# FFN1 by half output blocks for all eight token tiles, its last block ahead of attention, and attention in six PSUM banks

## The diff under test

FFN1 now goes by 16 half blocks of 256 outputs. All eight tiles are open at once, two in each of four banks, and each piece of weights (now 8 chunks of 128 inputs by 256 outputs) passes all tiles in turn; `wring` has eight slots, two half blocks. A `gen` group stands after the second piece of a half block and one at its end (14 half blocks). `xpc`, the residual's pieces, grows from four to eight slots, loaded and stored as whole blocks of 512; the eviction is by 256 columns. The eighth block is computed ahead of attention like the others, with the last half block by tiles (`f1_last`), and its result goes through memory with the rest of the row. Row loads move from the queue of SyncE to that of GpSimd. Attention uses six banks rather than four, and the squares of a row come in two instructions of 2048 columns after its last addition, not in eight of 512 between the GELUs. FFN2 reads the same half pieces, interleaved into four slots of 8 chunks by 512 outputs. The number of bytes of weights is the same. Removed lines whose old code stands above are mostly left out.

```diff
-    w2t = at("w2t", W2R * 4096 + 512, BF16, 2, dyn)
-    w1t = at("w1t", 2 * 4096, BF16, 2, dyn + 41984)
-    mkt = at("mkt", 2 * ATW, F32, 4, dyn + 58368)
-    atst = at("atst", 2 * ATW, BF16, 2, dyn + 61568)
-    junk = at("junk", 512, BF16, 2, dyn + 63168)
-    xpc = at("xpc", XR * 512, F32, 4, dyn + 64192)
+    w1t = at("w1t", 2 * 4096, BF16, 2, dyn)
+    mkt = at("mkt", 2 * ATW, F32, 4, dyn + 16384)
+    atst = at("atst", 2 * ATW, BF16, 2, dyn + 19584)
+    xpc = at("xpc", NJ * 512, F32, 4, dyn + 32768)
+    hrow1 = at("hrow1", 2 * D, BF16, 2, dyn + 32768)
+    w2t = at("w2t", W2R * 4096 + 512, BF16, 2, dyn + 49152)
+    junk = at("junk", 512, BF16, 2, dyn + 91136)
+    scrap = at("scrap", 2048, BF16, 2, dyn + 90880)
...
             def x_load(ob, j):
-                n = ob * 8 + j
-                if n >= XR:
-                    sync.wait_ge(st_x1[n % XR], 16 * (n // XR))
-                    sync.wait_ge(ac_sq, n - XR + 1)
-                sync.dma_start(out=xpc[:, (n % XR) * 512:(n % XR) * 512 + 512],
+                if ob > 0:
+                    sync.wait_ge(st_x1[j], 16 * ob)
+                    sync.wait_ge(ac_sq1, 8 * (ob - 1) + j + 1)
+                else:
+                    sync.wait_ge(pe_tr, 4 * NJ)
+                sync.dma_start(out=xpc[:, j * 512:j * 512 + 512],
                                in_=xn[j * 128:(j + 1) * 128, ob * 512:(ob + 1) * 512]
...
+            for h in range(1, NH):
+                sz_load(h + 1)
+                q_load(4 * h + 4)
+                q_load(4 * h + 5)
+                if h == NH - 1:
+                    sz_load(17)
+                if h % 2 == 0:
+                    for j in range(NJ):
+                        x_load(h // 2, j)
+                q_load(4 * h + 6)
+                q_load(4 * h + 7)
...
+            def row_load(j, part):
+                lo, hi = ((0, 3584), (3584, D))[part]
+                g.wait_ge(st_x1[j], 16 * (7 + part))
+                g.dma_start(out=row[:, (j % 3) * D + lo:(j % 3) * D + hi],
+                            in_=x1_d[j * 128:(j + 1) * 128, lo:hi]).then_inc(row_ld[j % 3], 16)
+            row_load(0, 0)
+            row_load(1, 0)
+            row_load(0, 1)
+            row_load(1, 1)
+            for j in range(2, NJ):
+                if j == 2:
+                    g.wait_ge(ac_sq1, 64)
+                    for k in range(NJ):
+                        g.wait_ge(st_x1[k], 16 * 8)
+                else:
+                    g.wait_ge(st_x2[j % 3], 16 * (j // 3))
+                    g.wait_ge(ln_norm, LNS[3, j - 3] + 1)
+                    g.wait_ge(ac_sq3, 2 * (j - 2))
...
+            def f1_open(h, k):
+                if h > 0:
+                    t.wait_ge(dv_f1, f1_bank_count(h - 1, k))
+                ob = h // 2
+                q = 32 * (ob % 4)
+                o = (ob // 4) * 512 + (h % 2) * 256
+                t.matmul(psb[k][:].rearrange("p (a o) -> p a o", o=256), halves_bf[q:q + 1, :],
+                         fb_bf[q:q + 1, o:o + 256].unsqueeze(1).to_broadcast([1, 2, 256]),
                          start=True, stop=False)
+            def f1_chunks(h, g, j):
+                o = (j % 2) * 256
+                for cc in range(8):
+                    ins = t.matmul(psb[j // 2][:, o:o + 256], hTc(j, 8 * g + cc),
+                                   w1ch(4 * h + g, cc), start=False,
+                                   stop=(g == 3 and cc == 7 and j % 2 == 1))
+                if g == 3 and j % 2 == 1:
+                    ins.then_inc(pe_f1, 1)
+            def f1_half(h):
+                for g in range(4):
+                    t.wait_ge(dq, 4 * h + g + 1)
+                    for j in range(NJ):
+                        if g == 0:
+                            if h == 0:
+                                t.wait_ge(ev_d, 2 * j + 2)
+                                t.wait_ge(ev_a, 2 * j + 2)
+                            if j % 2 == 0:
+                                f1_open(h, j // 2)
+                        f1_chunks(h, g, j)
+                    if g == 1 and h in GEN_MID:
+                        gen(GEN_MID[h])
+                for S in GEN_END.get(h, []):
+                    gen(S)
+            def f1_last(h):
+                t.wait_ge(dq, 4 * h + 4)
+                for j in range(NJ):
+                    if j % 2 == 0:
+                        f1_open(h, j // 2)
+                    for g in range(4):
+                        f1_chunks(h, g, j)
...
             def attention(j):
+                t.wait_ge(tr_ld[0], 16 * (j + 1))
                 for b in range(8):
+                    i = 8 * j + b
+                    if i >= 6:
+                        t.wait_ge(dv_at, i - 5)
+                    elif i < 4:
+                        t.wait_ge(dv_f1, f1_bank_count(NH - 1, i))
+                    else:
+                        t.wait_ge(dv_gen, 32)
+                    q = 32 * (b % 4)
+                    t.matmul(at_bank(i)[:], ones_bf[q:q + 1, :],
+                             b2_bf[q:q + 1, (b // 4) * 512:(b // 4) * 512 + 512],
+                             start=True, stop=False)
                     parts = at_parts(b)
                     for k, (S, lo, hi) in enumerate(parts):
                         o = S * 396 + lo - (128 * S - REACH)
+                        ins = t.matmul(at_bank(i)[:, lo - 512 * b:hi - 512 * b], hTc(j, S),
                                        at_sb[:, o:o + hi - lo],
                                        start=False, stop=(k == len(parts) - 1))
+                    ins.then_inc(pe_at, 1)
...
+            def f2_chunks(ob, i, j):
                 if i == 0:
                     if ob == 0:
+                        t.wait_ge(tr_ld[1], 16 * (j + 1))
                     f2_open(ob, j)
+                t.wait_ge(dq, 64 + 8 * ob + 2 * i + 2)
+                for cc in range(8):
+                    ins = t.matmul(f2_bank(j), hTc(j, 8 * i + cc), w2ch(4 * ob + i, cc),
...
+                f1_half(h)
+            f1_last(NH - 1)
             t.wait_ge(at_ld, 16)
-            attention(0)
-            for j in range(1, 5):
-                slots("f1", 7, 7, (j + 1,), False, False)
+            for j in range(NJ):
                 attention(j)
-            slots("f1", 7, 7, (6, 7), False, True)
-            attention(5)
-            attention(6)
-            attention(7)
...
+            for i in range(4):
+                for j in range(6):
+                    f2_chunks(0, i, j)
+                if i >= 2:
+                    f2_chunks(0, i - 2, 6)
+                    f2_chunks(0, i - 2, 7)
+            for j in (6, 7):
+                f2_chunks(0, 2, j)
+                f2_chunks(0, 3, j)
...
+                if m < 64:
+                    if m >= 8:
+                        v.wait_ge(pe_f1, 4 * (m // 4 - 1))
+                    w = wring[:, (m % 8) * 2048:(m % 8) * 2048 + 2048].rearrange(
+                        "p (c o) -> p c o", o=256)
+                else:
+                    d = (m - 64) // 2
+                    if d < 4:
+                        v.wait_ge(pe_f1, 4 * (15 if d < 2 else 16))
+                    elif d % 4 == 3:
+                        v.wait_ge(pe_f2, f2_count(d // 4 - 1, 7))
                     else:
+                        v.wait_ge(w_rel, 3 * (d // 4 - 1) + d % 4 + 1)
+                    w = wring[:, (d % 4) * 4096:(d % 4) * 4096 + 4096].rearrange(
+                        "p (c o) -> p c o", o=512)[:, :, half * 256:half * 256 + 256]
...
+            def evict_f1(h):
+                for k in range(4):
+                    v.wait_ge(pe_f1, f1_bank_count(h, k))
+                    for j in (2 * k, 2 * k + 1):
+                        if h % 2 == 0:
+                            v.wait_ge(xp_ld[j], 16 * (h // 2 + 1))
+                        x = xpc[:, j * 512 + (h % 2) * 256:j * 512 + (h % 2) * 256 + 256]
+                        o = (j % 2) * 256
+                        ins = v.scalar_tensor_tensor(
+                            x, psb[k][:, o:o + 256], 1.0, x, op0=ALU.mult, op1=ALU.add,
+                            accum_out=sums[:, 8 + 16 * j + h:9 + 16 * j + h])
...
+            for h in range(1, NH):
+                evict_f1(h - 1)
+                dequant(4 * h + 4)
+                for S in GEN_END.get(h - 1, []):
+                    mask_gen(S)
+                dequant(4 * h + 5)
+                if h in GEN_MID:
+                    mask_gen(GEN_MID[h])
+                dequant(4 * h + 6)
+                dequant(4 * h + 7)
+            evict_f1(NH - 1)
+            for j in range(2):
+                ln_front(2, j)
+                ln_norm_row(2, j)
+            for j in range(NJ):
                 add_gelu(j)
+                if j + 2 < NJ:
+                    ln_front(2, j + 2)
+                    ln_norm_row(2, j + 2)
+                if j < 4:
+                    dequant(68 + j)
                 ln_front(3, j)
                 ln_norm_row(3, j)
...
+            def squares_f1(ob):
```

(224 more changed lines are left out.)

388 lines of the change are left out of this document (122 added, 266 removed).

## The computation

```python
def ffn(x):                    # the same weights both times
    w = (qweight * scales + scaled_zeros).reshape(4096, 4096)   # groups of 128 inputs
    return einsum('bsi,oi->bso', x, w) + bias
def attn(x):
    a = einsum('ds,td->st', w1, w2) * sparse_mask               # a band of width about 400
    return gelu(einsum('bds,st->bdt', x, a) + b2)
x = x + 0.5 * ffn(layernorm(x))
x = x + attn(layernorm(x))
x = x + 0.5 * ffn(layernorm(x))                                 # x is 8192 x 4096 f32
```

## The kernel as it stood

| what | us |
|---|---|
| median of 3 runs (range) | 1678.27 (1671.77 to 1801.99) |
| the profiled execution's own time | 1658.11 |
| its span, slowest core (all: 1637.6 to 1656.4) | 1656.4 |
| PE busy | 1300.3 (79%) |
| DVE busy | 810.0 (49%) |
| ACT busy | 223.4 (13%) |
| PE idle ahead of FFN1's matmuls, ended by VectorE's second pass of weights | 158.5 |
| DMA mean rate | 214 GB/s |

### Its profile

One profiled execution on the slowest core, in us unless ns is written; L12 is line 12 of the kernel. 1 busy time (PEld: TensorE's weight loads), 2 busy tenths in 40 slices (PEclk: granted clock), 3 DMA queues, 4 the chain that ended last, 5 costly groups with the idle time before them and its releaser, 6 DMA issues.

```text
span 1656.4 us, 17471 instructions; the slowest of 8 cores (1637.6 to 1656.4 us)
## 1 busy us (share of the span) xinstructions
PE 1300.3 (79%) x6325; PEld 612.8 (37%) x6432; DVE 810.0 (49%) x779; ACT 223.4 (13%) x407; POOL 61.6 (4%) x117
## 2 busy tenths in 40 slices
PE   1126993985968949869689558888799979999999
PEld 1124541542533515325235224433334434444444
DVE  2446125245244252362443545545657786767651
ACT  4553000000100000000000036545000000000000
POOL 2000000000000100000000000000000000000000
PEclk9757996997978969969879858775889989999999
DMA  9998996895997978969967869966766777675751
GB/s 243 253 264 208 199 203 198 195 212 191 213 220 178 226 222 192 217 192 212 212 185 204 275 196 272 291 170 187 231 227 196 261 243 233 219 257 199 248 175 51
DMA packets 146323, 354.94 MB, mean 214 GB/s; under 512 B 75520, under 2 KB 80528, under 8 KB 118592
## 3 DMA queue, kind: packets, MB, share of 16 engines
q1 hardware_dynamic: 109824, 224.42, 44.2%
q0 software_dynamic: 13376, 77.88, 27.1%
q10 hardware_dynamic: 23040, 51.52, 8.3%
HBM read 353.57 MB, written 51.51 MB: 245 GB/s over the span
## 4 chain that ended last, share of the span: by engine, by line
PE 44%; DMA 31%; DVE 13%; issue 6%; ACT 4%; SPq 2%; DVEq 0%; ACTq 0%
PE psb L517 15%; DMA qring<-qw 13%; PE psb L583 9%; DMA x_d<-xpc 8%; DVE qring L656 6%; PE psg L537 6%; DMA xrow<-xp 5%; PE psg L583 4%; PE ptr L583 4%; DVE wring L667 4%; PE psb L551 3%; DMA hT<-hrow 2%; PE psb L500 2%; DMA row<-xn 1%; ACT hrow L875 1%
## 5 line engine op out<-in xcount | busy, mean ns | idle before, releaser
L517 PE MATMUL psb<-wring,hT 128*128 128x512 bf16 x1984 | 496.3, 408 | 165.4 <-DVE wring L667 158.5
L656 DVE TENSOR_TENSOR qring<-qring,s_sb 128x2048 f32<-128x2048 int32 x128 | 292.9, 2288 | 350.7 <-DMA qring<-qw 233.3
L517 PEld LDWEIGHTS psb<-wring,hT 128*128 128x128 bf16 x2048 | 205.3, 103 | 454.2 <-issue 251.5
L667 DVE TENSOR_TENSOR wring<-qring,z_sb 128x2048 bf16<-128x2048 f32 x128 | 293.5, 2293 | 22.2 <-DVE qring L656 21.3
L583 PE MATMUL psb<-wring,hT 128*128 128x512 bf16 x1004 | 243.1, 390 | 8.2 <-DVE wring L667 6.7
L537 PE MATMUL psg<-w2t,w1t 128*128 128x400 bf16 (+4 forms) x1408 | 179.6, 288 | 0.0
L583 PEld LDWEIGHTS psb<-wring,hT 128*128 128x128 bf16 x1024 | 99.0, 99 | 133.7 <-issue 23.9
L537 PEld LDWEIGHTS psg<-w2t,w1t 128*128 128x128 bf16 x1408 | 125.1, 99 | 54.6 <-issue 3.7
L899 ACT ACTIVATE junk<-xpc 128x512 bf16<-128x512 f32 x56 | 35.3, 630 | 719.5 <-DVE xpc L732 716.9
L583 PE MATMUL psg<-wring,hT 128*128 128x512 bf16 x500 | 122.1, 381 | 0.5
L583 PE MATMUL ptr<-wring,hT 128*128 128x512 bf16 x501 | 120.7, 379 | 0.6 <-issue 0.2
(11 more groups left out here) (56 smaller groups left out, 460.2 us busy)
## 6 DMA issues: line engine op xcount, KB each, us to landing
qring<-qw SPq DMA_DIRECT2D x128, 1024.0 KB, 7.0
w1t<-w POOLq DMA_DIRECT2D x32, 1024.0 KB, 20.9
w2t<-w POOLq DMA_DIRECT2D x32, 1024.0 KB, 13.1
xrow<-xp SPq DMA_DIRECT2D x8, 2048.0 KB, 29.8
x_d<-row ACTq DMA_DIRECT2D x8, 2048.0 KB, 7.7
ypc<-x_d SPq DMA_DIRECT2D x64, 256.0 KB, 7.7
y_out<-ypc ACTq DMA_DIRECT2D x64, 256.0 KB, 6.9
xpc<-xn SPq DMA_DIRECT2D x56, 256.0 KB, 12.9
```

Source lines behind the costliest of these rows:

```text
L517: ins = t.matmul(psb[gs[k] % 4][:], hTc(j, c), wch(m, c % 4), start=False, stop=(c == NC - 1))
L656: v.tensor_tensor(qf, qi, s_sb[:].unsqueeze(1).to_broadcast([128, 4, 512]), op=ALU.mult).then_inc(dq_mul, 1)
L667: v.tensor_tensor(wring[:, w0:w0 + 2048].rearrange("p (c o) -> p c o", o=512), qf, z_sb[:].unsqueeze(1).to_broadcast([128, 4, 512]), op=AL ...
```

## A guess before measuring

The prediction took the DMA engines to bound an FFN1 block, at 97 us; 84 us gained in FFN1, less 18 in attention and 8 in FFN2, made 58 us less than 1678 us: 1620 us, range 1560 to 1690.

## Measured

Run time went up by 8.5%.

The changed kernel is slower: a median of 1839.1 us against 1677.35 us over four timed runs each, and a ratio of 1.085 (95% interval 1.068 to 1.101). The medians are of all runs, but the ratio leaves out those in the chip's slower state, in which one die's cores run longer and at a lower clock, and sets 1806.38 and 1828.63 us against 1671.77 to 1678.27 us. The profiled execution took 1806.38 us with a span of 1804.4 us; the one before had 1656.4 us.

A forecast was written before the change was run, and what follows sets the result against it.

The forecast's parts named there:

- FFN1's matmuls: In an FFN1 block, 512 matmuls of 256 columns take 56 us, running at their columns' rate; TensorE's work totals 80 us.
- FFN1's DMA bound: In FFN1, about 96 us of DMA work bounds a block at 97 us, 12 us less; seven blocks save 84 us.
- The eighth block and the lead: Before attention's tiles: about 60 us for block eight alone, then about 28 us for its last results through memory, norm and transposes.
- A tile of attention: In attention, eight tiles at about 20 us each, from VectorE's chain of 160 us; the whole stage 248 us, 18 us more.
- FFN2: FFN2 stays nearly as it is, 5 to 10 us longer for coarser slots.
- The prediction's rival: FFN1 gives back only 30 us, attention's serial chain adds 75 us: about 1723 us; slower by over 2% given 0.12.

## Review

### Why the prediction was wrong

The prediction was 1620 us, 3.4% faster; the kernel took a median of 1839 us, and by the ratio of 1.085 it is 8.5% slower. The main cause is the order and company of the transfers, in two places, and not the engines' work. First, in FFN1 the residual is loaded and stored in bursts of eight, and the last weights of every second half block stand in SyncE's queue behind loads that wait for those stores. Second, in attention the row loads run beside DMA transposes and on the path of every tile. Moving the weights ahead of the residual alone brought the ratio from 1.085 to 1.043, issuing the row loads from SyncE behind the transpose alone to 1.037, and both to 1.008. TensorE's granted clock is not the cause: it was 0.88 in FFN1 (0.87 before), and where it fell, to 0.54 in attention (0.71 before) and so near the lower of its two levels, 1.2 GHz, TensorE had been waiting for VectorE.

**FFN1's matmuls.** The prediction put a narrow matmul at about 110 ns from a split group of 200 columns on average at 86 ns. That was right: 128 of them took 13.99 us, 109 ns each, where a matmul of 512 columns took 219 ns. Loading weights anew for each half block cost nothing that shows: the first block, in which TensorE hardly waits, took 81.1 us, and 80 were forecast.

**FFN1's DMA bound, the first step that failed.** The prediction read DMA engines busy 0.87 of 110 us as 96 us of work per block, and let all seven blocks shrink to 97 us. The work was about right; the forecast was not, since it assumed that the engines would be kept full, and gave the queue that feeds them no waits. They were busy 0.82 of a block of 115.6 us, which is 95 us. The chain shows why: eight stores issued together took a median of 29.8 us to land and 60.7 us at most (9.8 and 18.6 us before, where pairs of them were spread over a block); the residual's loads of the next block waited for them; and two loads of weights waited in the same queue, though their own buffers were free. VectorE then had no weights, and as it works in order, evictions came late and TensorE waited 203.7 us. So 84 us of expected gain became 33 us of loss. (The forecast also counted a gain for the first block, which had little to give: it took 79.6 us before and 81.1 us after.) With the weights first and the row loads moved, the share over FFN1 rose from 0.84 to 0.91, and the six blocks behind the first took 107 us each, from 118; that is still far from 97, and little less than the 113 us before the change. What holds them there is in part argued: leaving out the stores, some 8% of what a core moves in FFN1, and with them the residual's wait for them, gave back 7%, as if the bytes were the bound.

**The eighth block and the lead.** About 60 us for the block alone and 28 us of lead were forecast; 59.1 and 27.7 us (1010.8 to 1038.5) were measured.

**A tile of attention, the second step that failed.** The prediction put a tile at 20 us by counting VectorE's and ScalarE's work, and gave the row loads no place on the path. For four rows the last piece landed 24 to 41 us after its issue, and the tiles that waited for them came 37 to 54 us apart; VectorE waited 97 us for rows. Two things made them count. One is the overlap: the load of a row and the transpose of the tile three before it are released by the same norm. Issued from two queues they ran side by side, and the row's last piece took 39.88 us; issued from the same GpSimd queue after the transpose, it took 11.62 us, and the stage 239.4 us in place of 305.1. The Trainium skill, "DMA: Bandwidth & Descriptors", section "Queues, rings and completion order", states that each DMA engine takes turns between the queues it has work for, a packet at a time. No run here shows these turns, nor why a load and a transpose side by side take longer than both in a row; that stays open.

The other thing is slack. Three row buffers serve both kernels, and the norm at a tile's end frees one. Before, VectorE first touched the row loaded into it at the end of the next tile, to add the eighth block's result; now it norms that row in the middle of the next tile, two tiles ahead of its attention. VectorE's waits for rows in the stage, before the change and then with the weights first and the row loads on SyncE (us in total, times, longest):

```profile
DVE row L732 <- DMA row<-xn: 17.7, 3, 8.8
```

```profile
DVE hrow L734 <- DMA row<-x_d: 49.4, 6, 9.9
```

So part of the wait stays when the overlap is gone: attention then takes 243.9 us where 188 were forecast, a tile 26 us on average. That the missing slack is the reason is read from the order of the code; no run gives it back.

**FFN2.** A small loss of 8 us was forecast; FFN2 to the end of the span was 19 us shorter. Part of it may be that more weights were ready at its start; no run isolates it.

**What is left with the transfers mended.** Before, the eighth block and attention together took 232.7 us, TensorE's matmuls filling the gaps of a serial chain. Apart, and with the weights first and the row loads on SyncE, they took about 59 + 244 = 303 us. Of these 70 us more, FFN1's first seven blocks give back 33 (756 to 723 us) and FFN2 22; the rest is the ratio of 1.008. No run moves the eighth block alone, so what of the 70 us is its move is not shown.

**The prediction's rival.** It said that FFN1 would give back only 30 us and that a tile would come to 27 us through its serial chain, for 1723 us. It named the right stage with the wrong reason. An addition (690 ns before, 687 after) and a norm (2413 ns in both) had not changed in length, and VectorE's waits for ScalarE in the stage came to 64 us before and 60 us after; the waits for transfers had grown.

### What to carry to other kernels

Before merging or reordering loops, list for every queue what each entry waits for: an entry that waits for a store holds back all that stands behind it, however ready. Ask of each load on a new queue what will run beside it, and how long before its use its buffer comes free; a median landing time read in the old order, such as 8.1 us here, says little about the new one. A DMA share below one is a gain only if something will issue transfers into it.

### What the runs showed of the hardware

A DMA transpose of 1 MB in bf16 and the load of a 2 MB row on another queue slowed each other far beyond their sum: the transpose landed after 46.6 us and the row's two pieces after 27.11 and 39.88 us, where one after the other they took 8.43, 11.34 and 11.62 us. A high DMA share then went with a low rate (0.99 at 168 GB/s, against 0.74 at 213 GB/s without the overlap). And a burst of eight stores, 144 packets each, took about as long with 1 KB as with 2 KB per partition row (66.9 and 69.5 us), while stores as small at another place in the same blocks landed after a median of 10.9 us.
